# Last attention layer of a four-layer graph kernel: the maxima over edges by quarter groups, and the sums over edges, in one loop

## What was changed

A third way through the first loop, `l3_stream`, is chosen where each quarter of a group (256 edges) has its destinations within 32 nodes, and windows two groups apart do not overlap. It does the maxima and the sums in one loop. The maxima are taken for four heads at a time (4 heads by 32 rows fill the 128 partitions), by quarters, so 2 reductions of 128x1024 into 4 columns each serve all 8 heads; the maxima of the 8 heads by nodes stay in an SBUF table `top`, merged quarter by quarter at positions read from memory. The window of the group two behind is then copied out of the table, transposed, made into bounds, and used for that group's sums. The match matrix for the sums goes from VectorE to ScalarE (`match_of`). The second loop is then an empty path. `windows` works out the new flag and the positions of the quarters. `l3_bounds` stays, for the nodes' own weights. The core of the diff:

```diff
-def either(k, t, windowed, general):
+def either(k, t, windowed, general, narrow=None):
     paths = []
-    for way in (windowed, general):
+    for way in (windowed, general) + ((narrow,) if narrow else ()):
         with ExitStack() as ctx:
             paths.append(way(k, t, ctx).engines)
-    def run(eng, name):
+    def wide(eng, name):
         flag = eng.value_load(t.flag[0:1, 0:1], min_val=0, max_val=1)
         with eng.If(flag == 1):
             if name in paths[0]:
@@ -110,6 +111,17 @@
         with eng.Else():
             if name in paths[1]:
                 paths[1][name](eng)
+    def run(eng, name):
+        if narrow is None:
+            wide(eng, name)
+            return
+        flag = eng.value_load(t.flag3[0:1, 0:1], min_val=0, max_val=1)
+        with eng.If(flag == 1):
+            if name in paths[2]:
+                paths[2][name](eng)
+        with eng.Else():
+            wide(eng, name)
...
+            quarters = nodes_f[:].rearrange("g (u q r) -> g q u r", u=TILES, q=QUARTS)
+            step(dve, dve.tensor_reduce(ends[:, 2:2 + QUARTS], quarters, AX.XY, ALU.min))
+            step(dve, dve.tensor_reduce(ends[:, 2 + QUARTS:ENDS], quarters, AX.XY, ALU.max))
             dve.sem_inc(spans_ready, 1)
+            for n in range(QUARTS):
+                step(dve, dve.tensor_scalar(rel4[:].rearrange("g (u q r) -> g q u r", u=TILES, q=QUARTS)[:, n],
+                                            quarters[:, n], ends[:, 2 + n:3 + n], None, ALU.subtract))
...
+            lo4 = all_ends[:, :, 2:2 + QUARTS]
+            step(dve, dve.tensor_copy(t.base4[:], lo4))
+            step(dve, dve.tensor_tensor(span4[:], all_ends[:, :, 2 + QUARTS:ENDS], lo4, ALU.subtract))
+            step(dve, dve.tensor_reduce(widest[:], span4[:], AX.XY, ALU.max))
+            step(dve, dve.tensor_scalar(t.flag3[:], widest[:], float(NARROW), None, ALU.is_lt))
+            step(dve, dve.tensor_tensor(t.flag3[:], t.flag3[:], t.flag[:], ALU.mult))
+            step(dve, dve.tensor_tensor(span[:, 0:NG - 2], all_ends[:, 2:NG, 0], all_ends[:, 0:NG - 2, 1], ALU.subtract))
+            step(dve, dve.tensor_reduce(widest[:], span[:, 0:NG - 2], AX.X, ALU.min))
+            step(dve, dve.tensor_scalar(apart[:], widest[:], 0.0, None, ALU.is_gt))
+            step(dve, dve.tensor_tensor(t.flag3[:], t.flag3[:], apart[:], ALU.mult))
+            step(dve, dve.tensor_tensor(span[:, 0:NG - 1], all_ends[:, 1:NG, 0], all_ends[:, 0:NG - 1, 0], ALU.subtract))
+            step(dve, dve.tensor_reduce(widest[:], span[:, 0:NG - 1], AX.X, ALU.min))
+            step(dve, dve.tensor_scalar(apart[:], widest[:], 0.0, None, ALU.is_ge))
+            step(dve, dve.tensor_tensor(t.flag3[:], t.flag3[:], apart[:], ALU.mult))
...
+            step(dve, dve.tensor_copy(ends[:, :, 0:HEADS], a_all[:, :, HEADS:2 * HEADS]))
+            step(dve, dve.tensor_copy(ends[:, :, HEADS:2 * HEADS], a_all[:, :, 0:HEADS]))
...
+def l3_streamed(k, t, ctx):
+    return Path()
+def l3_stream(k, t, ctx):
...
+    PASSES = 2
+    HP = HEADS // PASSES
+    assert HP * NARROW == P
...
+    top = k.sb("s_top", [HEADS, NT], F32, ctx)
+    top_win = k.sb("s_top_win", [P, P], F32, ctx)
...
+    def _(pool):
+        def gather(b):
+            for u in range(TILES):
+                pool.indirect_dma_start(
+                    out=xg[b][:, u, :], out_offset=None, in_=t.x3[:],
+                    in_offset=bass.IndirectOffsetOnAxis(ap=idx[b][:, u:u + 1], axis=0)).then_inc(gathered[b], 16)
+        def add_rows(g, b):
+            w = pool.value_load(t.base[0:1, bass.ds(g, 1)], min_val=0, max_val=N)
+            pool.wait_ge(rows_ready, g + 2)
+            pool.wait_ge(added, (g + 1) * 16)
+            pool.sem_inc(rows_free, 1)
+            pool.dma_start(t.l3_dst[bass.ds(w, P), :], rows[b][:], accum_op=ALU.add).then_inc(added, 16)
...
+        with pool.Fori(0, NITER - 2) as i:
+            for b in range(2):
+                g = i * 2 + b
+                pool.wait_ge(loaded[b], (i + 3) * (16 * LOADS))
+                pool.wait_ge(split_done, g + 3)
+                pool.wait_ge(kept, g + 3)
+                waited(pool, tick)
+                gather(b)
+                add_rows(g, b)
...
+        def prepare(m, b, turn):
+            step = steps(split_step, m * 4)
+            a, pt = xg[b][:, :, D:W], parts[b]
+            dve.wait_ge(gathered[b], turn * (16 * TILES))
+            step(dve.tensor_copy(pt[:, :, 0, :], a))
+            step(dve.tensor_tensor(rest[:, 0], a, pt[:, :, 0, :], ALU.subtract))
+            step(dve.tensor_copy(pt[:, :, 1, :], rest[:, 0]))
+            step(dve.tensor_tensor(rest[:, 1], rest[:, 0], pt[:, :, 1, :], ALU.subtract))
+            dve.tensor_copy(pt[:, :, 2, :], rest[:, 1]).then_inc(split_done, 1)
+        def reduces(m):
+            for a in range(PASSES):
+                dve.wait_ge(mm_done, m * PASSES + (a + 1))
+                dve.tensor_reduce(red[:, a, :], ps[a][:], AX.X, ALU.max).then_inc(red_done, 1)
+            dve.wait_ge(red_done, m * PASSES + PASSES)
+            dve.tensor_tensor(spread[:], over(red[:].rearrange("p a q -> p q a").unsqueeze(3), [P, QUARTS, PASSES, HP]),
+                              over(own[:].unsqueeze(1).unsqueeze(1), [P, QUARTS, PASSES, HP]),
+                              ALU.mult).then_inc(spread_done, 1)
+        def merge(m):
+            step = steps(merge_step, m * QUARTS)
+            dve.wait_ge(placed, m + 1)
+            for n in range(QUARTS):
+                w = dve.value_load(t.base4[0:1, bass.ds(m, 1), n:n + 1].rearrange("p g q -> p (g q)"),
+                                   min_val=0, max_val=N)
+                step(dve.tensor_tensor(top[:, bass.ds(w, NARROW)], top[:, bass.ds(w, NARROW)],
+                                       p_put[:, n * NARROW:(n + 1) * NARROW], ALU.max))
+            dve.sem_inc(merged, 1)
+        def pick_window(g):
+            w = dve.value_load(t.base[0:1, bass.ds(g, 1)], min_val=0, max_val=N)
+            dve.tensor_copy(top_win[0:HEADS], top[:, bass.ds(w, P)]).then_inc(window_picked, 1)
+        def window(g, b, turn):
+            step = steps(dm_step, g * 7)
+            dve.wait_ge(loaded_e[b], turn * (16 * LOADS))
+            dve.wait_ge(window_turned, g + 1)
+            dm = ends[b]
+            step(dve.tensor_tensor(mx[:], p_win[:, 0:HEADS], dm[:, HEADS:2 * HEADS], ALU.max))
+            step(dve.tensor_tensor(mx[:], mx[:], dm[:, 0:HEADS], ALU.add))
+            step(dve.scalar_tensor_tensor(out=dm[:, HEADS:2 * HEADS], in0=mx[:], scalar=0.2, in1=mx[:],
+                                          op0=ALU.mult, op1=ALU.max))
+            step(dve.tensor_copy(win[:, 0], dm[:]))
+            step(dve.tensor_tensor(dm_rest[:, 0], dm[:], win[:, 0], ALU.subtract))
+            step(dve.tensor_copy(win[:, 1], dm_rest[:, 0]))
+            step(dve.tensor_tensor(dm_rest[:, 1], dm_rest[:, 0], win[:, 1], ALU.subtract))
+            dve.tensor_copy(win[:, 2], dm_rest[:, 1]).then_inc(dm_done, 1)
+        def match_at(g, b, turn):
+            dve.wait_ge(loaded_e[b], turn * (16 * LOADS))
+            dve.tensor_scalar(at[b][:].rearrange("p u e -> p (u e)"), row_e[b][:], t.lane[:, 0:1], None,
+                              ALU.is_equal).then_inc(at_done, 1)
+        def alpha(g):
+            step = steps(al_step, g * 2)
+            x = t.x_edge[:, bass.ds(g * TILES, TILES), :]
+            dm = p_dm[:, 0:TILES * 2 * HEADS].rearrange("p (u a) -> p u a", u=TILES)
+            dve.wait_ge(kept, g + 1)
+            dve.wait_ge(fetched, g + 1)
+            step(dve.tensor_tensor(al[:], x[:, :, D:W], dm[:, :, 0:HEADS], ALU.add))
+            step(dve.scalar_tensor_tensor(out=al[:], in0=al[:], scalar=0.2, in1=al[:], op0=ALU.mult, op1=ALU.max))
+            dve.tensor_tensor(al[:], al[:], dm[:, :, HEADS:2 * HEADS], ALU.subtract).then_inc(al_done, 1)
+        def message(g, b):
+            x, m = t.x_edge[:, bass.ds(g * TILES, TILES), :], msg[b]
+            dve.wait_ge(exp_done, g + 1)
+            dve.tensor_tensor(m[:, :, 0:HEADS * D].rearrange("p u (h d) -> p u h d", d=D),
+                              over(x[:, :, 0:D].unsqueeze(2), [P, TILES, HEADS, D]),
+                              over(m[:, :, HEADS * D:WM].unsqueeze(3), [P, TILES, HEADS, D]),
+                              ALU.mult).then_inc(msg_done, 1)
+        prepare(0, 0, 1)
+        reduces(0)
+        prepare(1, 1, 1)
+        merge(0)
+        reduces(1)
+        match_at(0, 0, 1)
+        merge(1)
+        pick_window(0)
+        with dve.Fori(0, NITER - 1) as i:
+            for b in range(2):
+                g = i * 2 + b
+                window(g, b, i + 1)
+                prepare(g + 2, b, i + 2)
+                alpha(g)
+                message(g, b)
+                reduces(g + 2)
+                match_at(g + 1, 1 - b, i + (b + 1))
+                merge(g + 2)
+                pick_window(g + 1)
+        window(NG - 2, 0, NITER)
+        pick_window(NG - 1)
+        alpha(NG - 2)
```

(315 more changed lines are left out.)

24 lines of the change are left out of this document (18 added, 6 removed).

## The program it belongs to

```python
    src = concatenate([_s, _d, _loop])            # 25000 + 25000 + 3125
    dst = concatenate([_d, _s, _loop])
    _o = argsort(dst, stable=True)
    src, dst = src[_o], dst[_o]
...
        a_src = jnp.einsum('nhc,hc->nh', xp, att_src)
        a_dst = jnp.einsum('nhc,hc->nh', xp, att_dst)
        alpha = jax.nn.leaky_relu(a_src[src] + a_dst[dst], NEG_SLOPE)
        m = jax.ops.segment_max(alpha, dst, num_segments=n)
        ea = jnp.exp(alpha - m[dst])
        denom = jax.ops.segment_sum(ea, dst, num_segments=n)
        attn = ea / (denom[dst] + 1e-16)
        msg = xp[src] * attn[..., None]
        out = jax.ops.segment_sum(msg, dst, num_segments=n)
        return out.mean(axis=1) + bias_gat
```

## Baseline

| | before |
|---|---|
| median of 3 runs | 3626.63 us |
| the profiled execution | 3628.44 us |
| its span | 3626.8 us |
| PE / DVE / ACT / POOL busy | 71% / 81% / 40% / 59% |
| mean granted TensorE clock, share of full speed | 0.871 |

### Its profile

How to read it: one execution, slowest core, us unless ns; L and a number is a source line. 1 busy time by engine, 2 the same in 40 slices (tenths; PEclk the granted TensorE clock), 3 DMA queues, 4 the chain that set the end, 5 groups by cost and what they waited for, 6 DMA issues and landing times. The chain is left out here.

```text
span 3626.8 us, 95805 instructions
## 1 busy us (share of the span) xinstructions
PE 2585.6 (71%) x32310; PEld 1800.4 (50%) x32362; DVE 2927.4 (81%) x5064; ACT 1461.3 (40%) x3255; POOL 2145.2 (59%) x2075
## 2 busy tenths in 40 slices
PE   2688788878608787878884499962878877388644
PEld 2577777777604444444442489861222222177532
DVE  2499999999739999999996599962999999588633
ACT  0366666666504444444443122211555555111011
POOL 0188888888816777777774488861666666211100
PEclk9999999999957878888777699985999999699855
DMA  3444554454441111111113755552222222444400
GB/s 45 95 66 63 68 68 61 68 69 64 56 73 26 27 25 28 26 28 27 27 25 33 78 80 85 80 72 34 63 62 62 67 63 63 85 82 85 102 0 6
DMA packets 408479, 202.61 MB, mean 56 GB/s; under 512 B 321512, under 2 KB 357320, under 8 KB 408404
## 3 DMA queue, kind: packets, MB, share of 16 engines
q1 hardware_dynamic: 281060, 152.84, 18.4%
q0 software_dynamic: 127376, 49.28, 17.0%
HBM read 160.62 MB, written 41.33 MB: 56 GB/s over the span
## 5 line engine op out<-in xcount | busy, mean ns | idle before, releaser
L711 POOL DMA_INDIRECT l_src<-w_rows_s,w_to x416 | 702.7, 1689 | 162.2 <-issue 120.3
L725 DVE TENSOR_SCALAR w_oh<-w_row_s,node_id 128x1024 bf16<-128x1024 f16 x1325 | 565.0, 492 | 11.7 <-DMA w_emb<-in_embU 11.7
L2398 POOL DMA_INDIRECT m_xg<-t_x,m_idx x432 | 407.8, 944 | 273.3 <-DMA m_row<-in_dst_idx 149.2
L858 PE MATMUL w_p_g<-h2p,w_oh 128*128 128x96 bf16 x10600 | 490.0, 207 | 106.0 <-DVE w_oh L725 106.0
L1648 PE MATMUL w_pg<-w_wa,w_featT 64*128 64x384 f32 x1680 | 469.0, 660 | 133.0 <-DVE w_prod L1515 128.1
L858 PEld LDWEIGHTS w_p_g<-h2p,w_oh 128*128 128x128 bf16 x10600 | 465.5, 99 | 138.3 <-DVE w_oh L725 121.5
L1401 POOL DMA_INDIRECT w_xg<-t_x,w_idx x432 | 417.2, 966 | 160.8 <-issue 152.9
L2448 DVE TENSOR_REDUCE m_red<-m_ps 128x1 f32<-128x1024 f32 x416 | 494.3, 1219 | 15.0 <-issue 9.6
L1515 DVE TENSOR_TENSOR w_prod<-w_pg,hid 128x768 f32<-128x768 f32 x416 | 394.5, 948 | 22.1 <-PE w_pg L1648 22.1
L1943 POOL DMA_INDIRECT l_src<-w_rows,w_to x156 | 335.3, 2149 | 90.8 <-ACT w_rows L2018 43.3
L1524 DVE TENSOR_REDUCE w_out<-w_prod 128x48 f32<-128x768 f32 x416 | 383.5, 943 | 0.0
(11 more groups left out here) (305 smaller groups left out, 4077.1 us busy)
## 6 DMA issues: line engine op xcount, KB each, us to landing
m_row<-in_dst_idx SPq DMA_DIRECT2D x55, 512.0 KB
w_row_s<-src_row SPq DMA_DIRECT2D x108, 256.0 KB
w_row_d<-dst_rel SPq DMA_DIRECT2D x108, 256.0 KB
w_row<-dst_rel SPq DMA_DIRECT2D x108, 256.0 KB
w_feat<-in_edge_feat SPq DMA_DIRECT2D x54, 128.0 KB
w_xg<-t_x,w_idx POOLq DMA_INDIRECT x432, 2.4
m_xg<-t_x,m_idx POOLq DMA_INDIRECT x432
l_dst<-w_rows POOLq DMA_DIRECT2D x52, 132.0 KB, 3.5
```

The costliest lines, as they stand in the source:

```text
L711: pool.indirect_dma_start(out=t.l0_src[n][:], out_offset=bass.IndirectOffsetOnAxis(ap=to[b][:, u:u + 1], axis=0), in_=rows_s[b][:, u, :], ...
L725: ins_ = dve.tensor_scalar(oh[c][:, j, :], row_s[b][:], t.node_id[:, c * BC + j:c * BC + j + 1], None, ALU.is_equal)
L858: mm = pe.matmul(p_g[b][:, u, :], oh[c][:, j, u * P:(u + 1) * P], t.h2p[:, c * BC + j].rearrange("p a d -> p (a d)"), start=False, stop=False)
L2398: pool.indirect_dma_start(out=xg[b][:, u, :], out_offset=None, in_=t.x3[:], in_offset=bass.IndirectOffsetOnAxis(ap=idx[b][:, u:u + 1], axi ...
```

## Expected

VectorE bounds the first old loop, TensorE and VectorE the second; the joined loop is one chain: 16.8 us a group, 50 iterations 840 us, plus 30, 870 against 835; with stage savings and costs net +30: 3655 us, range 3570 to 3760.

## Measured

New time over old: 1.0414, so slower.

The changed kernel takes 3778.71 us (median of 3 runs, 3769.31 to 3781.51) against 3626.63 us: ratio 1.0414, 95% interval 1.0385 to 1.0442. It is slower by 152 us. The forecast was 3655 us, in a range that ended at 3760.

What follows compares the result with a forecast made beforehand.

Steps and rivals of the forecast that it cites:

- the mechanism: New joined loop: the added work lies on one chain through VectorE's program order, 16.8 us a group against 16.1 before.
- the length of TensorE's sums in the new loop: TensorE's sums for a group, ahead of the placement: 3.8 us, plus 0.4 us for a lower granted clock.
- the window's copy: New loop, after the merge: copying the window out costs 0.8 us a group.
- six of eight reductions go: VectorE's reductions in the first loop: the change takes 6 of 8 away, 7.3 us a group.
- the step that failed: New loop: VectorE waits for the placement, which stands behind the sums on TensorE and ends near 7.4 us after the logits.
- the allowance for the clock: New loop: 0.4 us a group added for sums at a lower granted clock, as TensorE idles half the time.
- the merge: New loop: four chained steps, each a register load (0.29 + 0.16 us), an operation of about 0.2 and its wait: 3.4 us.
- The window steps: New loop, after the window's transpose and return: eight chained steps at 0.23 us each, 1.9 us a group.
- the splitting with the logits and the loop's turn: End of the group's chain: splitting 1.1 us, logits 0.8 with 0.1 of waiting, loop's turn 0.2.
- prologue and tail: Before and after the new loop's 50 iterations: together some 30 us.
- the stages around the loop: Stage boundary and second loop's start save about 15 us; quarters, flag and wider broadcast in the windows stage cost about 10.
- The way to the other side: New loop: loads overlap waits, placement slips in before the sums' end costs; about 15 us a group, near 3565 us; faster 0.30.

## Review

### Why the prediction was wrong

The direction was right, slower, and so was the mechanism; the size was not: +28 us forecast, +152 us measured. The term that failed is the length of TensorE's sums in the new loop: 3.8 us and 0.4 for a lower clock were put in, and they took 5.9.

- **Main cause.** In the joined loop the steps of a group hang on each other in one chain through VectorE, TensorE and ScalarE, and nothing of another group fills it: a group takes 18.65 us, where the two loops before took 16.1 together, and VectorE is busy 442 of 920 us there. It was busy 547 of 572 us in the first loop before and 230 of 263 in the second. The two largest standstills are 4.7 us a group ahead of the first merge step, all but the last 0.85 us of it because TensorE works off that group's sums before it places the maxima by node (the placement), and about 4.3 us of register loads ahead of the four merge steps and the window's copy, those 0.85 us included. Moving the placement ahead of the sums alone brought the kernel to 0.994 of the time before; moving the loads alone to 0.993. With the narrow maxima in their own loop and the old second loop it took 0.986. So the loss is that of joining the loops in this order of work.
- **Right: six of eight reductions go, and it does not pay.** 416 reductions became 104, and VectorE's busy time fell by 310 us.
- **Wrong, the step that failed: the placement was to end 7.4 us after a group's logits, 7.8 with the allowance for the clock.** It ends at about 9.5: the sums take 5.9 us, where the estimate took the 3.8 us of a row at full clock and added 0.4. The rest of the step held: the 7.4 us are 2.7 to the end of the message, the 3.8 of the sums and 0.9 that the prediction does not name, and the sums' start behind the scores took 0.6 us and the placement 0.3. The row of before came from a loop with TensorE busy 231 of 263 us at a granted clock of 0.98; in the new loop it is busy 504 of 920 at 0.64, and two neighbouring groups' sums ran at 0.71 (5.3 us) and 0.59 (6.5 us). In the kernel before, the first sums of the second loop ran at 0.66 and took 5.7 us, a later group's at 1.00 took 3.8: the same matmuls, so their length follows the clock. The page TensorE: Matmul & The Clock Gate of the Trainium skill, section "Part 1: The HAM clock gate", has a throttled state of 1.2 GHz and a full one of 2.4 GHz, and has activity release the throttle; the rows agree with a lower clock at lower activity. Extra matmuls in two gaps of each group raised the mean clock to 0.73, yet the sums still began at 0.50, took 6.0 us, and the time was unchanged (ratio 1.0423), so "busier" in the mean was not enough.
- **Wrong by less: the merge was sized 3.4 us and took 4.05, the window's copy 0.8 and took 1.14.** A load was priced by its two instructions, 0.29 + 0.16 us; the gap that it leaves on VectorE is 0.83 us (0.94 for the copy). The window steps (1.6 instead of 1.9 us) and the splitting with the logits and the loop's turn (1.9 instead of 2.2) were a little cheaper. Together the terms give 18.8 us against the 16.8 forecast, 1.7 of the 2.0 from the sums; the mean of the loop is 18.65, and 1.85 x 50 = 92 us of the miss of 124.
- **Wrong by less: prologue and tail** take 983 - 50 x 18.65 = 50 us, not 30, and the stages around the loop cost 4 us where a gain of 5 was expected. That makes 29 of the other 32 us. The gain of 5 was a saving of 15 and a cost of 10 in the `windows` stage; measured, the saving was 18, `windows` cost 4, the last layer's setup about 4, and 11.6 us came in the first layer. No line of that layer was changed; it took as long as before when the maxima alone were changed, and the cause stays open.
- **The way to the other side** was told as a placement that slips in front of the sums and loads that overlap with waits, about 15 us a group. The change does neither: as TensorE's order stands, sums before placement, it cannot slip. With the placement ahead of the sums, or with the loads issued right behind the message, a group takes 15.3 us; with both, as that way has it, 16.9. That 15 was met by either alone is luck. The page PSUM — Partial Sum Buffer of the Trainium skill, section "Engine vs sequencer instructions", says that matmuls start and complete in program order; the trace agrees: in the group shown the placement starts as the sums end (3026.57 us, sums until 3026.64), 3.4 us after its input was ready.
- **The costs do not add.** Both edits together took 16.9 us a group, ratio 1.019, worse than either alone: then the sums hold back the window's transpose (4.4 us), and the loads' 1.4 us are exposed.

### What to carry to other kernels

When two loops are joined, write the new loop as one chain across the engines' program orders and ask of each long block (here 5.9 us of sums) what stands behind it in its engine's queue that another engine waits for; a pipeline that is two groups deep in its data is not so in time if every engine works through the same group's steps in turn. Price a TensorE block by rows at the clock that the new loop will have, not the old one, and a register load ahead of a dependent small operation by the gap that it leaves. Test the parts of a compound change alone: here one half was a gain of 1.4%, and the joining turned it into a loss of 4.1%.

### What was not expected of the hardware

- A register load from SBUF leaves 0.83 us on VectorE between two dependent operations of 0.18 us, though its TENSOR_LOAD is 0.30 us and each of its two FUSED_REGOPS at most 0.19. With the loads issued earlier the four steps took 1.10 us in one piece, so the gap without a load is some 0.13 us. The page DMA: Bandwidth & Descriptors of the Trainium skill, section "Latency and other measured facts", has a floor of about 600 ns for a `tensor_load`; the instruction itself is half of that here, and the whole gap more.
- Such loads, put behind a 2.29 us operation that is already running, overlap with it: of five loads, some 3.7 us by the gaps that they left before, only 1.36 us showed.
- The granted clock was at full while the 24 extra matmuls ran and 0.69 in the sums of the same group, 0.50 as these began and 1.00 as they ended: within one group of some 18.7 us it goes up and down again.
- A first loop of the narrow maxima ran at a granted clock of 0.50 throughout and lost nothing by it, since GpSimd's gathers set its pace.
